# Keys of the gathered strips: one pass over all, or two halves

**Trace summary.** The page is one execution under the profiler, slowest core; times in us unless marked ns, Lnnn a source line. Parts: engine busy times, 40 slices in busy tenths (PEclk is TensorE's granted clock), DMA queues, the critical chain, the costliest instruction groups (busy, mean ns, idle before and its releaser), DMA issues.

```text
span 4644.9 us, 86825 instructions
## 1 busy us (share of the span) xinstructions
PE 4156.8 (89%) x29913; PEld 2793.4 (60%) x29913; DVE 2278.7 (49%) x4771; ACT 1105.7 (24%) x2235; POOL 2936.2 (63%) x2905
## 2 busy tenths in 40 slices
PE   3356899989999999998799999999978999999998
PEld 1232455555666666666566667666655666666666
DVE  3459999877776566557522222232331222222223
ACT  4240223323444444444301111111110000000001
POOL 5205777888765555530277777777757777777776
PEclk8559999999999999999899999999989999999999
DMA  6344334443554455444688878787859887878785
GB/s 169 96 132 120 102 117 142 143 135 126 178 170 169 175 178 188 166 178 135 204 265 243 247 236 246 232 244 230 245 180 286 241 243 231 244 229 242 227 243 168
DMA packets 389592, 899.75 MB, mean 194 GB/s; under 512 B 93705, under 2 KB 242826, under 8 KB 381334
## 3 DMA queue, kind: packets, MB, share of 16 engines
q1 hardware_dynamic: 193272, 555.11, 35.2%
q0 software_dynamic: 133968, 275.85, 22.1%
q10 hardware_dynamic: 62000, 64.02, 4.9%
HBM read 660.96 MB, written 233.75 MB: 193 GB/s over the span
## 4 chain that ended last, share of the span: by engine, by line
PE 71%; DVE 13%; issue 5%; POOL 3%; ACT 2%; DMA 2%; SPq 2%; DVEq 1%; ACTq 1%; POOLq 0%
PE pair L927 33%; PE ps_misc L883 15%; PE sums L871 8%; PE pair L903 8%; DVE oh_s L1601 6%; DVE ol_s L1601 2%; PE pair L946 2%; PE pair L947 2%; SPq L657 1%; POOL rows_s L762 1%; PE pair L950 1%; PE pair L951 1%; POOL aggT L747 1%; DMA rows_s<-table,idx 1%; DMA win_s<-counts 1%
## 5 line engine op out<-in xcount | busy, mean ns | idle before, releaser
L762 POOL DMA_INDIRECT rows_s<-table,idx x2700 | 2840.2, 1052 | 1479.0 <-issue 805.6
L927 PE MATMUL pair<-parts_s,win_s 128*128 128x384 bf16 x9800 | 1695.0, 330 | 28.0 <-DMA win_s<-counts 28.0
L927 PEld LDWEIGHTS pair<-parts_s,win_s 128*128 128x128 bf16 x9800 | 960.6, 99 | 639.0 <-DMA win_s<-counts 30.9
L903 PE MATMUL pair<-oh_s,ol_s 128*128 128x392 bf16 (+1 forms) x4286 | 715.4, 301 | 129.1 <-DVE oh_s L1601 113.6
L1601 DVE TENSOR_TENSOR oh_s<-iota_w,keys 128x1568 bf16<-128x1568 f16 (+2 forms) x751 | 819.8, 1092 | 0.0
L1548 DVE TENSOR_TENSOR aggT<-aggT,sums 128x128 f32 x540 | 154.7, 286 | 1072.6 <-PE sums L871 1027.3
L871 PE MATMUL sums<-onehot_s,rows_s 128*128 128x128 bf16 x8100 | 551.4, 222 | 106.5 <-DMA rows_s<-table,idx 70.3
L871 PEld LDWEIGHTS sums<-onehot_s,rows_s 128*128 128x128 bf16 x8100 | 504.7, 99 | 176.1 <-issue 93.5
L903 PEld LDWEIGHTS pair<-oh_s,ol_s 128*128 128x128 bf16 x4286 | 377.4, 98 | 370.1 <-DVE oh_s L1601 139.5
L1601 DVE TENSOR_TENSOR ol_s<-iota_w,keys 128x512 bf16<-128x512 f16 (+3 forms) x751 | 404.1, 538 | 314.1 <-PE pair L903 309.6
L883 PE MATMUL ps_misc<-parts_s,win_s 128*128 128x384 bf16 x2450 | 452.0, 328 | 0.0
(11 more groups left out here) (175 smaller groups left out, 2114.1 us busy)
## 6 DMA issues: line engine op xcount, KB each, us to landing
win_s<-counts SPq DMA_DIRECT2D x700, 448.0 KB, 5.6
counts<-win_s SPq DMA_DIRECT2D x25, 3136.0 KB
counts<-aggT SPq DMA_DIRECT2D x25, 3136.0 KB
rows_s<-table,idx POOLq DMA_INDIRECT x2700
parts_s<-table SPq DMA_DIRECT2D x21, 1344.0 KB, 14.2
oh_s<-state ACTq DMA_DIRECT2D x150, 125.0 KB, 2.6
table<-raw ACTq DMA_DIRECT2D x100, 187.5 KB
state<-oh_s ACTq DMA_DIRECT2D x100, 125.0 KB, 3.4
```

What stands on the lines that cost most here:

```text
L762: pool.indirect_dma_start(rows[:, k, j, :], None, table, bass.IndirectOffsetOnAxis(ap=idx[:, k, j:j + 1], axis=0)).then_inc(s_got[k], 16)
L903: t = nc.tensor.matmul(pair[m % 2][:, j * 512 + at:j * 512 + at + n], ol_s[:, buf, q, :], oh_s[:, buf, q * n:(q + 1) * n], start=first, st ...
L927: t = nc.tensor.matmul(bank[:, 0:PARTS * P], window[:, b, :], parts[:, b, :], start=(b == 0), stop=(b == BLOCKS - 1))
```

**Timings so far.**

| what | value |
|---|---|
| time, median of 3 runs | 4647.72 us (4644.84 to 4649.88) |
| the profiled execution's own time | 4646.62 us |
| its span in the trace | 4644.9 us |
| PE busy | 4156.8 us (89%) |
| DVE busy | 2278.7 us (49%) |
| POOL busy | 2936.2 us (63%) |
| ACT busy | 1105.7 us (24%) |
| L747, 36 gathers, busy | 35.3 us |
| L1444 to L1451, six passes | 148.25 to 171.04 us of the span |

**Task.**

```python
def ref(x, lin_w, lin_b, weight, w_ih, w_hh, b_ih, b_hh, src, dst):
    h = x @ lin_w.T + lin_b
    for i in range(3):
        m = h @ weight[i]
        agg = jax.ops.segment_sum(m[src], dst, num_segments=12500)
        h = gru_cell(agg, h, w_ih, w_hh, b_ih, b_hh)
    return h

h = jnp.maximum(layernorm(x), 0.0)
out = x + ref(h, ...)
```

**Change tried.** The strips are split after the 18th of 36. Each half of the gathers has a semaphore of its own. VectorE waits for the first half, makes its keys in six passes over 128 x 2304 elements, and then does the same for the second half. TensorE waits for the keys of the first half ahead of its first nine rounds and for those of the second half ahead of the other nine. The number of gathers, of rounds and of elements stays as it was; VectorE has twelve passes of half the length.

```diff
+    FIRST_HALF = UC // 4 * 2
...
-        s_rows, s_uidx, s_ugot = sem("edge_rows_stored"), sem("slot_rows_chosen"), sem("slot_rows_gathered")
+        s_rows, s_uidx, s_ugot = sem("edge_rows_stored"), sem("slot_rows_chosen"), sems("slot_rows_gathered", 2)
...
                     pool.indirect_dma_start(gathered[:, u * P:(u + 1) * P], None, edge_rows,
-                                            bass.IndirectOffsetOnAxis(ap=listed_at[:, u:u + 1], axis=0)).then_inc(s_ugot, 16)
+                                            bass.IndirectOffsetOnAxis(ap=listed_at[:, u:u + 1], axis=0)).then_inc(s_ugot[u >= FIRST_HALF], 16)
...
-                pe.wait_ge(s_listed, 1)
                 for c in range(UC // 2):
+                    pe.wait_ge(s_listed, 1 if 2 * c < FIRST_HALF else 2)
                     if c >= 2:
                         pe.wait_ge(s_uC, 2 * c - 2)
...
-                dve.wait_ge(s_ugot, 16 * UC)
                 words = gathered.bitcast(i16).rearrange("p (n c) -> p n c", c=2)
                 by_slot = lambda a: a.rearrange("p (u n) -> p u n", n=P)
-                then(nc.vector.tensor_scalar(listed_hi, words[:, :, 0], 63.5, 1.0 / P, ALU.subtract, ALU.mult))
-                then(nc.vector.tensor_scalar(listed_hi, listed_hi, ROUNDING, None, ALU.add))
-                then(nc.vector.tensor_scalar(listed_hi, listed_hi, ROUNDING, None, ALU.subtract))
-                then(nc.vector.tensor_tensor(by_slot(listed_key), by_slot(words[:, :, 1]),
-                                             listed_node.unsqueeze(2).broadcast_to([P, UC, P]), ALU.subtract))
-                then(nc.vector.scalar_tensor_tensor(out=listed_key, in0=listed_key, scalar=float(BLOCKS), in1=listed_hi,
-                                                    op0=ALU.mult, op1=ALU.add))
-                nc.vector.scalar_tensor_tensor(out=listed_lo, in0=listed_hi, scalar=-float(P), in1=words[:, :, 0],
-                                               op0=ALU.mult, op1=ALU.add).then_inc(s_listed, 1)
+                for half, (a, z) in enumerate(((0, FIRST_HALF), (FIRST_HALF, UC))):
+                    hi_h, key_h, lo_h = (v[:, a * P:z * P] for v in (listed_hi, listed_key, listed_lo))
+                    words_h = words[:, a * P:z * P, :]
+                    dve.wait_ge(s_ugot[half], 16 * (z - a))
+                    then(nc.vector.tensor_scalar(hi_h, words_h[:, :, 0], 63.5, 1.0 / P, ALU.subtract, ALU.mult))
+                    then(nc.vector.tensor_scalar(hi_h, hi_h, ROUNDING, None, ALU.add))
+                    then(nc.vector.tensor_scalar(hi_h, hi_h, ROUNDING, None, ALU.subtract))
+                    then(nc.vector.tensor_tensor(by_slot(key_h), by_slot(words_h[:, :, 1]),
+                                                 listed_node[:, a:z].unsqueeze(2).broadcast_to([P, z - a, P]), ALU.subtract))
+                    then(nc.vector.scalar_tensor_tensor(out=key_h, in0=key_h, scalar=float(BLOCKS), in1=hi_h,
+                                                        op0=ALU.mult, op1=ALU.add))
+                    nc.vector.scalar_tensor_tensor(out=lo_h, in0=hi_h, scalar=-float(P), in1=words_h[:, :, 0],
+                                                   op0=ALU.mult, op1=ALU.add).then_inc(s_listed, 1)
```

**Outcome.** New time over old: 0.9986, so close to no change.

The changed kernel takes 4640.1 us (median of 20 runs, 4635.72 to 4645.52), the kernel before 4648.74 us beside it (median of 20 runs). The ratio over all the runs is 0.9986, 95% interval 0.998 to 0.9992: 6.5 us faster (3.7 to 9.3), a gain of 0.14% that is clear of the noise, where 15.5 us were forecast. The two medians alone lie 8.6 us apart.

A forecast was written before the change was run, and what follows sets the result against it. The prediction took the serial chain of gathers, key passes and transposes to set the time where the change acts. It summed -11.4 (passes) - 6.4 (rounds) + 2.3 (gather delay) = -15.5 us, giving about 4632 us, range 4626 to 4641.

The forecast's parts named there:

- one serial chain: From gathers to norm stage: GpSimd's gathers, VectorE's six passes, then TensorE's transposes with ScalarE copying set the time.
- 11.4 us saved on the passes: VectorE's key passes: 11.4 us instead of 22.8 stay behind the last landing, the first half falling within VectorE's old wait.
- 6.4 us on the rounds: TensorE's transposing rounds: nine instead of eighteen stay behind the last landing, 7.3 us instead of 13.7, saving 6.4.
- the charge for the gathers: GpSimd's gathers beside VectorE's first-half passes: 3.9 us of tensor_scalar passes x 1.22 / 2.03 gives 2.3 us delay.
- the same quick kind: VectorE's three tensor_scalar passes, 7.8 us together, look like the 2.03 us bf16 pass, against 4.96 us of the fourth.
- the prediction's slower case: Last 18 gathers: each stretched by 1.22 us, last landing 22 us later, kernel about 4652 us; chance of slower 0.04.
- that the saving reaches the end nearly whole: From the norm stage on: all that follows hangs on VectorE's verdict at 184.73, so a saving reaches the end nearly whole.

**Why the prediction was right in its way and wrong in its size.**

The main cause: the saving was 6.5 us (ratio 0.9986, 0.998 to 0.9992) instead of 15.5, because VectorE's passes over the first half hold up GpSimd's gathers of the second by 6.9 us, where 2.3 were charged, and because the 16 instructions that the change's waits add to TensorE's program lengthen its waits at loop restarts much later, which wasn't foreseen at all: in the profiled pair the lead of 10.5 us fell to 6.9 there. The measured 4640.1 us lies inside the forecast 4626 to 4641, but only at its edge: the width of the range took in what the sum had missed.

**What was right.** The place was the right one: GpSimd's gathers, VectorE's six passes, TensorE's transposes and the verdict on the data that VectorE takes from behind them are one serial chain, and what is taken from it reaches the norm stage, VectorE's next work. The forecast of 11.4 us saved on the passes came out as 10.8 (22.8 us behind the last landing before, 12.0 after), that of 6.4 us on the rounds as 6.1 (13.7 and 7.6). With 6.9 us of delay the sum is 10.0, and the norm stage began 10.1 us earlier, counted from the first gather. The earlier start can reach the end: with its waits on TensorE reduced from eighteen to two the kernel was 10.2 us faster than before (6.0 to 14.4), and its trace kept a lead of about 11 us to the end.

**The step that failed first: the charge for the gathers.** The prediction had read, in the trace of before, a gather of 2.16 us beside a bf16 pass of 2.03 us, where others take 0.94, took the three tensor_scalar passes to be of the same quick kind, and charged those alone. Their part came out: with only these three beside the gathers the stretch was 2.3 us. That was luck, since the ratio came from a pass of the other kind. The row it had read was of a tensor_tensor, with two inputs in SBUF, and so told of the other three passes, which were charged nothing because 4.96 us for the whole length looked slow. The row's pass was no quicker: 2.03 us for 1,800 elements of a partition are 1.13 ns each, as 4.96 us for 4,608 are 1.08, and a tensor_scalar pass at 2.56 us takes 0.56. These three cost 4.7 us. The row itself had the sign: that gather ended 0.82 us behind the end of its pass (110.83 + 2.16 against 110.14 + 2.03), and after the change the gathers beside the three two-input passes end 0.81 us behind them, while those beside tensor_scalar passes end 0.12 us behind. For these passes it matters where the operands lie. That is shown, not only argued: with the tensor_scalar passes' result and the other small operand in PSUM, so that no pass had more than one input in SBUF and none ran at the double rate of a tensor_scalar in SBUF, 16 us of passes lay over the same gathers, on the same tile, and no gather took more than 0.95 us; the norm stage began 16.9 us earlier than before. For the tensor_scalar passes this run changed place and rate together, so which of the two counts there isn't shown. That each of the last 18 gathers would be stretched, the prediction's slower case, didn't come: only the five beside the passes were.

The Trainium skill, "SBUF — State Buffer", section "Who interferes with whom", says that a VectorE instruction with two SBUF inputs contends with a GpSimd instruction that reads SBUF, and one in a 2-port mode with any. The traces agree: 2.28 to 2.99 us beside passes with two SBUF inputs and 1.54 and 2.49 us beside the double-rate ones, against 0.94. The Trainium skill, in the same section, also reports a probe in which `tensor_tensor` didn't stall a DMA, and infers the reason. For these gathers, which read their offsets from SBUF, the measurement says otherwise.

**The step that failed second: that the saving reaches the end nearly whole.** In the profiled pair the two traces lay 10.5 us apart until 2,572 us, and 6.9 at the end. The loops of layers 1 and 2 start anew three times each, and at each start TensorE waits, in the middle of a group of 15 products, for 3 to 5 us. Before, nine products ran ahead of this wait in layer 1, after the change one. A product is two instructions, a weight load and a matmul, so eight products are the 16 instructions that the change adds on TensorE ahead of the layers: the wait stands at a fixed place of the program, and the loop has moved against it. What TensorE waits for there is the program itself, by the traces: at all 48 such waits a transfer of 16,384 bytes of instructions had ended 1.2 to 1.7 us before TensorE went on. With one product to run meanwhile the wait shows more of its length: 13.8 us instead of 10.9 in layer 1, 11.6 instead of 11.0 in layer 2. An estimate of this part: 15 products take 1.00 us, so eight take 0.5, and six waits grow by some 3 us; all six together grew by 3.6.

The earlier start isn't the reason: the kernel before with only these waits added, without any lead, had one product ahead of the wait, too, 14.2 and 12.6 us of waits, and a time 3.3 us above before's (from 0.9 below to 7.4 above); the changed kernel with two waits had eight products ahead and 10.9 and 10.3 us. The counts of products and the waits settle where the wait lies and that it is longer. What it costs the kernel's time, some 3 us, isn't settled by the times alone, whose intervals touch.

The Trainium skill, "Runtime: NRT & Kernel Launch", section "Instruction fetch mechanics", says that programs are fetched in 16 KiB blocks and that a taken branch out of the window forces a fetch before execution goes on. The traces agree: at each of the 48 restarts, one transfer of 16,384 bytes of instructions ends 1.8 to 2.0 us before TensorE's first product behind the branch, and another 1.2 to 1.7 us before the end of the wait in the middle of the group; no run here varied the block itself.

**What stays open.** With those operands in PSUM, the kernel was 12 us faster than before (7 to 17) with a lead of 16.9 at the norm stage. Its restarts took 26.7 us in the two layers (21.9 before), which is about the difference. But its profiled execution, the longest of its seven, lost more than 6 us in layer 0: from 16.3 us the lead fell to 12.8 across the restart of layer 0's loop, where TensorE waited 3.0 and 6.2 us instead of once 3.9, and to 10.2 by 1,600 us, the reason of which was not traced. Nor does a trace lose just what its waits grew by: from 2,572 us to the end the six traces with the 18 waits lost 0.8 to 7.9 us, and their six waits were 2.0 to 4.9 us longer than before's. Each trace is of one execution, and the 20 executions of the kernel before differ by up to 11 us.

**What to carry to other kernels.**

Before VectorE work is moved beside gathers that GpSimd issues, count the SBUF inputs of each pass: here two of them, or a pass at double rate, held a gather up to just behind the pass's end (0.81 and 0.12 us), and with one operand in PSUM and no double rate no gather took more than 0.95 us. And judge a pass's kind by its time for one element, not by its length. A wait in each turn of an unrolled loop is an instruction of the program even where it never waits, and can be paid in loops far behind, as the 16 were here with some 4 us of longer waits in layers 1 and 2; compare, at a loop's restart, how many instructions run ahead of the wait in both traces. A gain of a few microseconds is found in the trace from stage to stage, since two runs of one kernel differ by as much (here up to 11 us).

**What the runs showed of the hardware that was not expected.**

- A gather of 128 rows of 512 bytes takes GpSimd 0.94 us and 0.30 us to the next. Beside VectorE passes with two SBUF inputs it took 2.28 to 2.99 us, to 0.81 us behind the pass; beside double-rate tensor_scalar passes in SBUF 1.54 to 2.49 us, to 0.12 us behind the pass; beside the same arithmetic with one operand in PSUM, none of it at double rate, 0.94 to 0.95 us.
- Behind each restart of the long loops of layers 1 and 2 TensorE waited 3.1 to 5.3 us, until 1.2 to 1.7 us after a transfer of 16,384 bytes of instructions had ended. Sixteen more instructions ahead of the loop moved the place of this wait by eight products and made the six waits of layers 1 and 2 about 4 us longer in all (23.9 to 26.8 us in six traces, 21.2 and 21.9 in the two without them).
